# Row statistics of the next sequence taken at the front of a mixer iteration

### What is the reference?

```python
x = x + attn_a(_layernorm(x, axis=-1), ...)   # attn_a is what follows

def attn_a(x, ...):
    h = _layer_norm(x, ln1_g, ln1_b)
    hh = _time_shift(h)
    k = (h * tm_mk + hh * (1 - tm_mk)) @ Wk.T      # v and r alike
    wkv = _wkv_run(k, v, tm_first, tm_decay)
    x = x + sigmoid(r) * wkv @ Wo.T
    h = _layer_norm(x, ln2_g, ln2_b)
    hh = _time_shift(h)
    kk = (h * cm_mk + hh * (1 - cm_mk)) @ Wkey.T
    kv = silu(kk) @ Wval.T
    sr = sigmoid((h * cm_mr + hh * (1 - cm_mr)) @ Wcr.T)
    return x + sr * kv
```

### Which lines change?

`bn_stats` of the next sequence's four tiles moves out of `first_norm` to the front part of the iteration on VectorE, right behind the product that signals `s_ready`, and writes to columns of its own, `st_x` (the columns `st6` are used by the second norm in between). `first_norm` keeps the aggregates, the root and the hand-over. For the first sequence the statistics are still taken inside `first_norm`. In iteration 0 the waits for the loaded input and constants move along. `tokf` now shares its place with `newton`.

```diff
-        tokf = sb("tokf", [P, PAIRS])
+        tokf = newton
+        st_x = sb("st_x", [P, SUB, 6])
...
+            def first_stats(b):
+                for s in range(SUB):
+                    dve.bn_stats(st_x[:, s, :], x_all[:, bass.ds(b * SUB + s, 1), :].rearrange("p a d -> p (a d)"))
+
             def first_norm(b, by_hand):
...
-                after()
-                stats(x_tile)
-                moments()
+                if by_hand:
+                    first_stats(b)
+                after()
+                for s in range(SUB):
+                    dve.bn_aggr(mv[:, s, :], st_x[:, s, :])
+                after()
...
                     dve.tensor_tensor(sr, sr, bank[:, 6:8, :], ALU.mult).then_inc(S["s_ready"], 1)
+                if nxt:
+                    if not prev:
+                        dve.wait_ge(S["x_loaded"], 16)
+                        dve.wait_ge(S["consts_loaded"], 16 * N_CONST)
+                    first_stats(b + 1)
                 if prev:
...
                 if nxt:
-                    if not prev:
-                        dve.wait_ge(S["x_loaded"], 16)
-                        dve.wait_ge(S["consts_loaded"], 16 * N_CONST)
                     first_norm(b + 1, False)
```

### What did one profiled run look like?

How to read it: one execution, slowest core, us unless ns; L and a number is a source line. 1 busy time by engine, 2 the same in 40 slices (tenths; PEclk the granted TensorE clock), 3 DMA queues, 4 the chain that set the end, 5 groups by cost and what they waited for, 6 DMA issues and landing times.

```text
span 778.3 us, 11220 instructions
## 1 busy us (share of the span) xinstructions
PE 646.2 (83%) x3188; PEld 406.6 (52%) x3188; DVE 458.1 (59%) x1454; ACT 298.5 (38%) x817; POOL 249.8 (32%) x194
## 2 busy tenths in 40 slices
PE   2779999999998798997299999999998679889800
PEld 1335846747577543443147657567677664334300
DVE  5352788888867552345363657977947864233316
ACT  1436265164335442231034357265464544232200
POOL 0102012002002467786141402222212227777720
PEclk9979999999999895579599999999999999575755
DMA  9993010100179838844595011310000984884469
GB/s 312 368 306 108 18 38 34 54 1 34 55 268 354 251 84 216 204 61 55 136 297 152 1 55 36 107 54 34 28 28 19 382 259 106 214 215 58 62 203 356
DMA packets 68366, 109.36 MB, mean 141 GB/s; under 512 B 7368, under 2 KB 46775, under 8 KB 67808
## 3 DMA queue, kind: packets, MB, share of 16 engines
q1 hardware_dynamic: 51392, 88.11, 34.4%
q0 software_dynamic: 11264, 12.31, 10.3%
q10 hardware_dynamic: 5664, 8.39, 3.0%
HBM read 77.35 MB, written 35.65 MB: 145 GB/s over the span
## 4 chain that ended last, share of the span: by engine, by line
PE 47%; DVE 19%; DMA 11%; issue 8%; DVEq 6%; ACT 4%; POOL 3%; ACTq 0%; POOLq 0%; SPq 0%
PE bank L838 11%; PE bank L830 9%; PE bank L1020 6%; PE bank L994 5%; DMA acc<-arena,dst_ring 5%; PE bank L1010 3%; PE bank L1132 3%; DMA arena<-zrows,src_ring 3%; DVE firsts L1305 3%; DMA arena<-acc 3%; PE bank L983 2%; DVEq L1309 2%; POOL arena L494 2%; PE bank L1128 2%; PE bank L1002 1%
## 5 line engine op out<-in xcount | busy, mean ns | idle before, releaser
L838 PE MATMUL bank<-wregion,arena 128*128 128x256 f32 x512 | 114.8, 384 | 3.3 <-DVE arena L1389 2.2
L830 PE MATMUL bank<-arena,wregion 128*128 128x512 f32 x224 | 103.7, 618 | 7.3 <-DVE arena L1206 4.4
L838 PEld LDWEIGHTS bank<-wregion,arena 128*128 128x128 f32 x512 | 98.0, 192 | 20.5 <-issue 3.3
L500 POOL DMA_INDIRECT acc<-arena,dst_ring x64 | 95.1, 1486 | 33.3 <-issue 18.1
L1488 DVE SCALAR_TENSOR_TENSOR arena<-arena,bank 64x96 f32<-64x96 f32 x128 | 40.1, 313 | 110.8 <-ACT arena L705 101.7
L1020 PE MATMUL bank<-wregion,arena 128*128 128x512 f32 x192 | 88.2, 606 | 1.8 <-ACT arena L718 1.4
L494 POOL DMA_INDIRECT arena<-zrows,src_ring x64 | 64.5, 1007 | 36.5 <-issue 22.0
L830 PEld LDWEIGHTS bank<-arena,wregion 128*128 128x128 f32 x224 | 43.3, 198 | 60.3 <-issue 48.9
L1020 PEld LDWEIGHTS bank<-wregion,arena 128*128 128x128 f32 x192 | 35.8, 194 | 42.0 <-issue 35.7
L561 POOL TENSOR_TENSOR arena<-arena 128x512 f32<-128x512 f32 x16 | 21.0, 1312 | 107.4 <-ACT arena L784 107.4
L700 ACT ACTIVATE arena<-bank 128x256 f32<-128x256 f32 x64 | 24.5, 383 | 73.2 <-PE bank L983 73.2
(11 more groups left out here) (194 smaller groups left out, 1135.0 us busy)
## 6 DMA issues: line engine op xcount, KB each, us to landing
wgu_ring<-w_gu SPq DMA_DIRECT2D x38, 384.0 KB, 4.1
arena<-w_gu SPq DMA_DIRECT2D x26, 384.0 KB, 8.2
acc<-zero SPq DMA_DIRECT2D x4, 2304.0 KB, 17.0
arena<-acc SPq DMA_DIRECT2D x18, 512.0 KB, 7.3
wdn_ring<-w_down SPq DMA_DIRECT2D x38, 192.0 KB, 5.7
zrows<-zW SPq DMA_DIRECT2D x8, 640.0 KB, 3.8
arena<-w_down SPq DMA_DIRECT2D x26, 192.0 KB, 4.9
acc<-ybuf SPq DMA_DIRECT2D x8, 512.0 KB, 3.0
```

Of the source, the lines that this page charges most:

```text
L500: pool.indirect_dma_start(a[:, :], bass.IndirectOffsetOnAxis(ap=dst_ring[0:USED, k:k + 1], axis=0), slot_out[0:USED, k, :], None, bounds_c ...
L830: last = pe.matmul(bank[:, dst + m, :], w[:, kb, at + m * P:at + (m + 1) * P], src[:, kb, :], start=(kb == 0), stop=(kb == KB - 1))
L838: last = pe.matmul(bank[:, dst + s // 2, (s % 2) * D:(s % 2 + 1) * D], lhs(s, kb), w[:, kb, :], start=(kb == 0), stop=(kb == blocks_in - 1))
```

### How long did it take before?

| | |
|---|---|
| time, median of 3 | 781.67 us (781.24 to 782.26) |
| profiled execution, its own time | 780.15 us |
| its span in the trace | 778.3 us, 11220 instructions |
| busy, share of the span: TensorE | 646.2 us, 83% |
| VectorE | 458.1 us, 59% |
| ScalarE | 298.5 us, 38% |
| GpSimd | 249.8 us, 32% |
| mean granted TensorE clock | 0.879 of full speed |

### Did it help?

New time over old: 0.9948, so faster.

| | before | after |
|---|---|---|
| time, median of 9 runs each | 781.21 us (779.0 to 782.26) | 776.26 us (774.89 to 780.12) |
| ratio, 95% interval | | 0.9948 (0.9925 to 0.997) |
| profiled execution, its own time | 780.15 us | 780.12 us |
| its span | 778.3 us | 778.3 us |
| mean granted TensorE clock | 0.879 | 0.877 |

The kernel became faster, by 2.3 to 5.9 us. The profiled execution of after is the slowest of its nine runs and no shorter than that of before; so the gain has to be looked for stage by stage, not in the span.

What follows compares the result with a forecast made beforehand. The prediction took two looped mixer iterations to be limited by a chain from VectorE's first_norm over ScalarE's rows to TensorE, idle 1.39 us. Twice 1.39, 2.8 us, off 781.67 gave 778.9 us, range 777.6 to 780.7.

Steps and rivals of the forecast that it cites:

- TensorE waits in the loop for rows that wait for VectorE: Two looped mixer iterations: TensorE idles 1.39 us for ScalarE's normalised rows; ScalarE stood 2.10 us for VectorE's x_bias.
- The size per iteration, 1.39 us: Each of two looped mixer iterations: TensorE can gain only the 1.39 us it idled after its third key block.
- the 1.4 to 1.5 of the forecast: first_norm in the loop: bn_aggr follows the drain directly, so ScalarE starts and ends 1.4 to 1.5 us earlier.
- Nothing given back at the front: Behind the s_ready product: VectorE's next wait for TensorE, 1.01 us, swallows the delay from the moved bn_stats.
- the push: VectorE at the front: 1.41 us of bn_stats less 0.86 us of idle time leaves a delay of 0.55 us.
- No gain in the first iteration: First mixer iteration: the chain lies on TensorE for 13.40 us up to the next rows' turning; earlier statistics bring nothing.
- The lower clock that was feared for the loop: Loop's 24 matmuls take 13.40 instead of 10.30 us, costing 3.1 us, total about 782.0 us; slower overall given 0.06.
- No later stage that waits for a time of its own: Stages after the loop: none seen waiting for its own time, so the 2.8 us should last, apart from granted clock.
- The sum: Whole kernel: 2 x 1.39 = 2.8 us less, out of 781.67 us, giving 778.9 us.
- The range: Whole kernel: 777.6 to 780.7 us; faster by over 0.2% given 0.77, within 0.2% 0.17, slower 0.06.

### Why the prediction went wrong though its main mechanism held

The main cause of the measured gain is the one forecast: the four bn_stats (1.41 us) left the chain from VectorE's scale and bias over ScalarE's normalised rows to TensorE's turning of them, in the two looped mixer iterations. An iteration went from 52.9 to 51.3 us. With the statistics put back into the chain, and the drain that stood ahead of them, it took 52.89 us again and the kernel 782.67 us, 1.002 of the time before (0.9996 to 1.0043).

- **TensorE waits in the loop for rows that wait for VectorE: right.** TensorE's idle time of 1.39 us ahead of the turning went away, and ScalarE's wait for x_bias fell from 2.10 to 0.50 us.
- **The size per iteration, 1.39 us: too small.** The two iterations gained 1.60 and 1.62 us. The prediction counted TensorE's idle time alone. In the chain of waits the eight turning matmuls also fell from 1.09 to 0.88 us, since they now follow the key block directly: 1.39 + 0.21 = 1.60 us. In the first iteration of the kernel before, where they follow directly too, they took 0.87 us. ScalarE came 1.60 us earlier and not the 1.4 to 1.5 of the forecast, as one drain left the chain with the statistics; taking that drain alone out of the kernel before gave 0.3 us per iteration (52.6 us). Whether ScalarE would have been early enough without it is not shown.
- **Nothing given back at the front: right.** Without any statistics in the loop the iteration took the same 51.3 us. VectorE's next wait for TensorE swallowed the push, as forecast, but the push was 0.10 us and not 0.55, in part because VectorE came to the front 0.28 us earlier against TensorE.
- **No gain in the first iteration: right.** Its 24 key matmuls stayed on the chain, 13.40 us before and 13.50 us after. The lower clock that was feared for the loop didn't come: the products there took 10.30 us before and after, at a granted clock of 1.00.
- **No later stage that waits for a time of its own, so that the gain should last to the end: this step failed.** The change also takes three drains out of VectorE's program. That moved short pauses of VectorE to other instructions in stages which the change doesn't touch. In the last mixer iteration, to which the prediction gave nothing, a pause of 0.49 us fell to 0.09, and the iteration went from 40.41 to 40.00 us. In the retention block a pause of 0.46 us appeared in one looped iteration and one of 0.23 us in the other. They made a product of VectorE start behind one of GpSimd, with which it contends, and the block lost 1.27 us (179.57 to 180.84 us). With three drains put in after the loop the changed kernel had 179.57 and 40.40 us; with three taken out, the kernel before had 180.87 and 40.01 us.
- **The sum.** Forecast were 2.8 us. The stages that repeat gave 3.2 + 0.4 - 1.3 = 2.3 us, from the 781.21 us of before that makes 778.9 us, the forecast itself, by luck: the steps that it had wrong take 0.5 us off the gain, and before measured 0.5 us less than the 781.67 us from which it was counted. These steps don't account for the time of 776.26 us, below the range of 777.6 to 780.7 us. The first comparison measured 781.21 - 776.26 = 4.95 us by the medians (2.3 to 5.9 by its interval); a second, of 12 runs against 35, measured 1.7 us by the medians, ratio 0.9966 (0.9939 to 0.9993). By the means the two gave 3.8 and 2.5 us.
- **The range: too narrow, for it gave the expert layers no spread of their own.** One and the same program took 169.13 and 171.88 us from the end of the mixer to the retention block, and the kernel before ran between 777.43 and 786.75 us in the 35 runs. Whether the expert layers, run over run, add a little to the 2.3 us stays open: the interval of the first comparison ends there, and no trace shows a fixed gain in them.

### What carries over to other kernels?

Work that depends only on data already at hand belongs in the idle time of an earlier wait, not in the chain that a busy engine ends up waiting for; its worth was here the idle time that it closed downstream (1.39 us) plus what the first instructions after that idle time had cost extra (0.21 us). A change that adds or drops instructions also moves everything behind it in that engine's program, and three drains were enough here to move 1.3 us: compare the lengths of untouched stages by marks in the chain, and before a loss there is laid to the change itself, put the same number of instructions back. Give a range the spread of stages whose length differs between executions of one program, even when three runs of before lie close together.

### What did the runs show of the hardware?

- Two elementwise products that read SBUF, one on VectorE (128x256) and one on GpSimd (128x512), delay each other, and the later one pays: VectorE's took 0.43 us when it started 0.08 us ahead and 1.27 us when it started 0.28 us behind. The Trainium skill, "SBUF — State Buffer", section "Who interferes with whom", says that a VectorE instruction with two SBUF inputs contends with a GpSimd instruction that reads SBUF, and that the order of issue decides who blocks. The trace agrees: started 0.04, 0.11 and 0.28 us behind, VectorE's product took 1.51, 1.44 and 1.27 us, and each time it ended 0.29 us after GpSimd's.
- A pause of 0.46 us without a named cause sits at the same instruction, the memset of ctop, in the changed kernel and in the kernel before with three drains taken out. It is in neither the kernel before nor the changed kernel with three drains put back. What the pause is, no row says. The Trainium skill, "Runtime: NRT & Kernel Launch", section "Instruction fetch mechanics", says that an engine's instructions are fetched in blocks of 256 and that crossing into the next is mostly hidden; no run here shows a block.
- The granted clock in the same 20 us of the first expert layer was 0.50, 0.63 and 0.71 of full speed in three executions, two of them of the same program, while the retention block had 1.00 in all of them. The layer's length doesn't follow its clock: it took 169.18 us at a mean of 0.78, 171.88 us at 0.83 and 167.41 us at 0.87.
